# Gate weights of five experts repeated over partitions by DMA from a DRAM copy instead of TensorE, and two bias products side by side

## The chip, the cores and the metric

The kernel runs on the eight cores of one Trainium2 chip. Each image of the batch of four belongs to two cores; both compute everything up to the pair attention, and there each takes half of the tokens. The cores exchange nothing. The metric is the time of the slowest core on the device in microseconds, the median of several runs.

## The reference

A chain of seven stages on an image of 64 channels and 32 x 32 pixels, 1024 tokens: two layers of a four-directional selective scan, an involution, self-attention, a mixture of eight experts, pair attention with tanh, and a second mixture ("lattice"). Only the mixture of eight experts is touched by the change:

```python
logits = xt @ Wr + br
probs = jax.nn.softmax(logits, axis=-1)
top_p, top_idx = jax.lax.top_k(probs, TOP_K)          # 2 of 8 experts
weights = top_p / top_p.sum(axis=-1, keepdims=True)
...
h = jax.nn.gelu(jnp.einsum('end,edh->enh', xe, W1) + b1[:, None, :], approximate=False)
y = jnp.einsum('enh,ehd->end', h, W2) + b2[:, None, :]
...
out = (weights[:, :, None] * sel).sum(axis=1)
```

The kernel computes all eight experts for all tokens and multiplies by a gate weight that is zero where an expert wasn't chosen.

## The kernel before

Every engine has a program of its own, written out in the order in which it runs, and the engines wait for each other on counters (`flag`). There is no scheduler: what is written is the order.

Ahead of the experts VectorE computes the gate weights, TensorE transposes them into P_m, ScalarE copies them as three bf16 parts into `wT_parts` (96 partitions), and VectorE copies them plain, in float32, into eight partitions of `wT`, which is the buffer `u_col` in the traces (line 1321). `plain_wT` counts the two halves of that copy.

The expert stage is a loop over eight experts `e` and two halves `h` of 512 tokens. TensorE's program has four kinds of work in it:

- `spread_e(e, h)`: one bf16 product of `wT_parts` with a constant table `pick`, which repeats the gate weights of expert `e` over all 128 partitions, into `P_m`. It waits until VectorE is done with what stood there (`gate_out`).
- `up(e, h)`: four products of 512 columns into `P_b` and `P_c`, the first layer of the expert (256 hidden values; weights and tokens in two parts).
- `down(e, h)`: two float32 products, each with 64 columns of weights, the first into the upper and the second into the lower 64 partitions of `P_y` (`own[0]`, `own[1]`). The traces count four instructions for them. They add up over all experts.
- the bias product: 64 columns, eight rows (one for each expert, out of `wT`), into the upper half of `P_y`, one for each half `h`, inside expert `e == 1`.

One turn of the loop, a step below, is `spread_e(e + 1, h)`, `up(e + 2, h)`, `down(e, h)`; the last two experts have no `up` left, and the last no `spread_e`. ScalarE makes gelu out of `P_b` and `P_c` into `soft` (line 965). VectorE multiplies that by the repeated weights in `P_m` into `prod` or `state`, alternating by expert (line 1328, called the gate below); it waits for gelu, for the spread, and, from the third expert on, for the down of two experts earlier, which read the same buffer. Behind the last down VectorE adds both halves of `P_y` into `X` (line 1336), and the next norm begins from `X`.

SyncE's program issues all DMAs. In the scan stage it loads rows of `bc_store` in DRAM, each repeated over 64 partitions (line 477). Behind the scan it has one thing left, the store of the result.

Most matmuls are recorded by the helper `half` and so have one line, L1404; they are told apart by their tiles: `P_m<-wT_parts,pick` is a spread, `P_y<-prod` and `P_y<-state` of 64 columns are downs, `P_y<-u_col` is a bias product. L1794 is up.

Of the kernel before, what the change touches and what calls it, by code (L numbers as in the profile page):

```python
# [24 lines left out]
L = HW * HW  # L25
# [16 lines left out]
TB = L // 128  # L42
QB = 2 * MINE // 128
E2, H2, TOP2 = 8, 256, 2
UN = 32
E3, TOP3 = 16, 6
PAIR_STEPS = 8
# [89 lines left out]
def program(nc, x, entry_w, layer_w, shared_w, pick_w, select_w, out):  # L137

    ctx = ExitStack()
    with ctx:  # L140
# [6 lines left out]
        def flag(name, per=1):  # L147
            return Flag(ctx.enter_context(nc.semaphore(name)), per)
# [72 lines left out]
        wT = u_col  # L221
        b1g = sb("b1g", [128, 2 * E2])
        hidden, gated = soft, (prod, state)
        logit, weight = b_turned[:, 0, 0:TB * E3], b_turned[:, 0, TB * E3:2 * TB * E3]
        unmixed = sb("unmixed", [128, 2, 128])
        skips = unmixed[:, 0, :]
# [196 lines left out]
                self.banks = [slice(h * HALF, h * HALF + blocks * 64) for h in range(2)]  # L423

        top_expert, top_lat = Choice(0, TB, P_y), Choice(1, QB, P_c)
        w_mm, up_mm, gate_out, down_mm = (flag(n, 2 * E2) for n in ("w_mm", "up_mm", "gate_out", "down_mm"))
        up_gelu, plain_wT = flag("up_gelu", 4 * E2), flag("plain_wT", 2)
        ffn_out = flag("ffn_out", 4)
        mine = flag("mine", 4)
        PART_MINE, MINE_OUT, PART_XMINE, XMINE_OUT = range(1, 5)  # L430
# [16 lines left out]
        def _(sp):  # L447
# [13 lines left out]
            for t in range(LAYERS):  # L461
# [41 lines left out]
                def upper_du(kk):  # L503

                    sp.wait_ge(*spread(t, kk, 0, of_du=True))
                    sp.wait_ge(du_mm.sem, du_mm.at(t, kk + 2))
                    sp.dma_start(du_high[lower, kk % 2, :], du_high[upper, kk % 2, :]).then_inc(high_du.sem, 16)
# [5 lines left out]
                for i in range(4, LOADS):  # L513
                    load_rows(i)
                    kind, j = ROW_LOADS[i]
                    kk, m = divmod(j, MS)
                    if kind == "C" and m == MS - 2 and kk + 1 < KD:
                        spread_steps(kk + 1)
                    if kind == "B" and m == 1 and kk:
                        spread_du(kk)  # L520
                        upper_steps(kk)
                    if kind == "C" and m == 0 and kk:
                        upper_du(kk)
            sp.wait_ge(y_ready.sem, y_ready.at())
            sp.dma_start(out, result[:]).then_inc(stored.sem, 16)
            sp.wait_ge(stored.sem, 16)
# [493 lines left out]
        def _(dve):  # L1020
# [301 lines left out]
            for e in range(E2):  # L1322
                for h, part in enumerate(halves):
                    dve.wait_ge(up_gelu.sem, up_gelu.at(0, 4 * e + 2 * h + 2))
                    dve.wait_ge(w_mm.sem, w_mm.at(0, 2 * e + h + 1))
                    if e >= 2:
                        dve.wait_ge(down_mm.sem, down_mm.at(0, 2 * e + h - 3))
                    nc.vector.tensor_tensor(
                        gated[e % 2][:, :, part], hidden[:, 2 * (e % 2):2 * (e % 2) + 2, part],
                        P_m[:, part].unsqueeze(1).broadcast_to([128, 2, HALF]), ALU.mult).then_inc(gate_out.sem, 1)  # L1330
            for h, part in enumerate(halves):
                dve.wait_ge(down_mm.sem, down_mm.at(0, 2 * E2 - 1 + h))
                for j, hidden_rows in enumerate(own):
# [68 lines left out]
        def _(pe):  # L1402
            def half(out, lhsT, rhs, part, start=True, stop=True):
                return nc.tensor.matmul(out[:, part], lhsT, rhs[:, part], start=start, stop=stop)  # L1404
# [415 lines left out]
                    up(e, h)  # L1820
            for e in range(E2):
                for h in range(2):
                    if e + 1 < E2:
                        spread_e(e + 1, h)
                    if e + 2 < E2:
                        up(e + 2, h)
                    down(e, h)
                    if e == 1:

                        half(P_y[0:C], sw("b2"), wT[96:96 + E2], halves[h], start=False, stop=False)  # L1830


            norm_pe(n_add, X[:], ffn_out, 4, 0)
# [227 lines left out]
```

## Time and profile before

| | before |
|---|---|
| median of 3 runs | 682.14 us (681.07 to 682.91) |
| profiled execution | 681.08 us |
| its span on the slowest core (core 4) | 679.3 us |
| spans of the eight cores | 675.7 to 679.3 us |
| busy share of the span: TensorE, VectorE, ScalarE, GpSimd | 81%, 78%, 75%, 57% |
| expert stage on core 4, first spread to first add into X | 533.99 to 573.10 us |
| packets on the queue of SyncE's DMAs | 15888, 55.50 MB |

The span is the time from a core's first to its last instruction; the time of an execution holds a little more. The busy shares are averages over stages with different limits; in the expert stage GpSimd does nothing. Times in the rows below count from the start of the span of core 4. The busy time of a TensorE instruction overlaps that of its neighbours, so what it costs is the distance from its start to the next one's.

### The profile page before, as it was taken

The page shows a single profiled execution, that of the slowest core. Times are in us where ns is not written, and L with a number is a line of the kernel's source. Part 1 is how long each engine was busy: PE and PEld are TensorE (multiplying, and loading weights), DVE is VectorE, ACT ScalarE, POOL GpSimd, SP SyncE. Part 2 cuts the span into 40 slices and gives each one's busy share as a digit, 9 for nine tenths or more (in the row PEclk, how much of TensorE's full clock was granted, in tenths as well). Part 3 has the DMA queues.
Part 4 walks back from the last instruction along what each step waited for, and adds up shares of the span by engine and source line. Part 5 has one row for each costly group of instructions (what it writes and reads, how often), then busy time and mean ns, then how long its engine had stood idle before and what let it go on. Part 6 is the DMA issues. An engine that isn't in the chain of part 4 may idle for free.

```text
span 679.3 us, 7659 instructions; the slowest of 8 cores (675.7 to 679.3 us)
## 1 busy us (share of the span) xinstructions
PE 551.0 (81%) x2645; PEld 289.8 (43%) x2645; DVE 530.5 (78%) x545; ACT 510.2 (75%) x904; POOL 390.4 (57%) x192
## 2 busy tenths in 40 slices
PE   8968686859779797768785976988799798888986
PEld 3533443424333244343443532344497533433464
DVE  2879899998999477999899999934643545789655
ACT  5699898897993589989889799332374644899962
POOL 2499989989887058999998999642430100000000
PEclk9998787798899998989787889998799899999999
DMA  8654844746532005484573663100000000000000
GB/s 258 235 129 122 194 102 118 177 109 163 134 77 62 0 10 130 112 198 108 133 177 86 170 138 87 47 1 0 1 1 0 1 0 1 0 1 1 1 1 9
DMA packets 15927, 55.99 MB, mean 82 GB/s; under 512 B 3056, under 2 KB 3568, under 8 KB 15632
## 3 DMA queue, kind: packets, MB, share of 16 engines
q1 hardware_dynamic: 15888, 55.50, 32.4%
q8 instruction: 21, 0.34, 0.2%
q14 instruction: 18, 0.15, 0.1%
HBM read 44.87 MB, written 1.18 MB: 68 GB/s over the span
## 4 chain that ended last, share of the span: by engine, by line
PE 27%; ACT 24%; DVE 7%; issue 2%; POOL 1%; DMA 1%; SPq 0%; DVEq 0%; ACTq 0%; POOLq 0%
ACT fourth L782 8%; PE P_y L1404 4%; PE P_m L1519 2%; PE P_b L1519 2%; PE P_y L1767 2%; ACT P_b L805 2%; ACT delta L994 2%; ACT soft L994 2%; ACT P_m L805 2%; ACT spare L994 2%; ACT fourth L994 1%; PE P_m L1758 1%; PE P_b L1794 1%; PE P_c L1794 1%; PE P_m L1404 1%
## 5 line engine op out<-in xcount | busy, mean ns | idle before, releaser
L782 ACT ACTIVATE fourth<-padded,b_turned 128x128 f32<-128x128 f32 x480 | 147.6, 388 | 13.8 <-PE P_b L1519 13.6
L581 POOL TENSOR_TENSOR prod<-prod,spare 128x1024 f32<-128x1024 f32 x42 | 98.4, 2363 | 8.1 <-DVE prod L1113 7.9
L1519 PE MATMUL P_m<-shared_weights,fourth 128*128 128x128 f32 x256 | 46.5, 340 | 63.0 <-ACT fourth L782 62.9
L1404 PE MATMUL P_y<-state,shared_weights 128*64 128x512 f32 x288 | 78.3, 664 | 12.1 <-DVE state L1122 6.2
L1113 DVE TENSOR_TENSOR_SCAN prod<-spare,P_m 128x1024 f32<-128x1024 f32 x32 | 73.0, 2281 | 13.8 <-ACT spare L805 11.9
L1113 DVE TENSOR_TENSOR_SCAN state<-P_m,fourth 128x1024 f32<-128x1024 f32 x32 | 72.8, 2275 | 8.8 <-issue 3.2
L1519 PEld LDWEIGHTS P_m<-shared_weights,fourth 128*128 128x128 f32 x256 | 36.7, 173 | 89.0 <-ACT fourth L782 83.7
L1113 DVE TENSOR_TENSOR_SCAN prod<-spare,P_b 128x1024 f32<-128x1024 f32 x32 | 72.3, 2259 | 0.0
L1404 PE MATMUL P_y<-prod,shared_weights 128*64 128x512 f32 x288 | 71.1, 609 | 0.0
L1113 DVE TENSOR_TENSOR_SCAN state<-P_b,nrm 128x1024 f32<-128x1024 f32 x30 | 68.1, 2270 | 0.0
L1122 DVE TENSOR_TENSOR state<-state,P_c 128x1024 f32<-128x1024 f32 (+1 forms) x60 | 67.7, 1167 | 0.0
L581 POOL TENSOR_TENSOR prod<-prod,fourth 128x1024 f32<-128x1024 f32 x22 | 51.4, 2359 | 7.6 <-DVE prod L1113 7.5
L564 POOL TENSOR_TENSOR fourth<-soft,spare 128x1024 f32<-128x1024 f32 x20 | 47.3, 2365 | 2.1 <-DMA spare<-bc_store 1.2
L564 POOL TENSOR_TENSOR nrm<-soft,spare 128x1024 f32<-128x1024 f32 x20 | 47.3, 2366 | 2.0 <-DMA soft<-soft 2.0
L1519 PE MATMUL P_b<-shared_weights,fourth 128*128 128x128 f32 x256 | 46.2, 340 | 0.9 <-DVE state L1113 0.9
L805 ACT ACTIVATE P_m<-lqhk,A_neg 128x1024 f32<-128x1024 f32 x32 | 35.6, 1111 | 10.9 <-DVE prod L1113 10.8
L679 ACT ACTIVATE spare<-P_m 128x256 f32<-128x256 f32 (+2 forms) x16 | 6.5, 410 | 48.3 <-PE P_m L1665 27.4
L1519 PEld LDWEIGHTS P_b<-shared_weights,fourth 128*128 128x128 f32 x256 | 40.9, 181 | 1.8 <-DVE state L1113 1.8
L805 ACT ACTIVATE spare<-delta,A_neg 128x1024 f32<-128x1024 f32 x34 | 38.7, 1139 | 2.1 <-DVE prod L1113 2.1
L1404 PEld LDWEIGHTS P_y<-state,shared_weights 128*64 128x64 f32 x288 | 19.6, 151 | 46.0 <-issue 35.8
L1404 PEld LDWEIGHTS P_y<-prod,shared_weights 128*64 128x64 f32 x288 | 21.2, 141 | 42.2 <-issue 42.2
L805 ACT ACTIVATE spare<-lqhk,A_neg 128x1024 f32<-128x1024 f32 x32 | 36.5, 1141 | 0.0
(343 smaller groups left out, 1149.6 us busy)
## 6 DMA issues: line engine op xcount, KB each, us to landing
spare<-bc_store SPq DMA_DIRECT2D x94, 256.0 KB, 4.5
fourth<-bc_store SPq DMA_DIRECT2D x46, 256.0 KB, 4.4
soft<-soft SPq DMA_DIRECT2D x18, 256.0 KB, 5.2
shared_weights<-in_shared_w SPq DMA_DIRECT2D x1, 3892.0 KB, 24.0
lqhk<-delta SPq DMA_DIRECT2D x12, 256.0 KB, 6.1
delta<-delta SPq DMA_DIRECT2D x6, 256.0 KB, 5.8
delta<-in_pick_w SPq DMA_DIRECT2D x1, 1024.0 KB, 10.3
bc_store<-bc_rows SPq DMA_DIRECT2D x4, 256.0 KB, 3.0
```

The source lines that it names most:

```text
L564: nc.gpsimd.tensor_tensor(drives_of[dh], (du_high if dh else du_low)[:, kk % 2, :], slots[load % 3], ALU.mult).then_inc(drive_out.sem, 1)
L581: last = nc.gpsimd.tensor_tensor(place(pair, dh), place(pair, dh), slots[load % 3], ALU.mult)
L782: last = nc.scalar.activation(to, du, ACT.Identity, scale=b_turned[:, kk // 2, n:n + 1])
L805: nc.scalar.activation((kept_decays if kept else spread_decays)[dh], step_high[:, kk, :] if dh else step_low[:, kk % 2, :], ACT.Exp, scale ...
L994: nc.scalar.activation(sums[g % 4][:, :, 0:N], sums[g % 4][:, :, 0:N], ACT.Tanh).then_inc(pair_tanh.sem, 1)
L1113: nc.vector.tensor_tensor_scan(place(pair, dh)[:, back], decay[:, back], drive[:, back], 0.0, ALU.mult, ALU.add).then_inc(scanned.sem, 1)
L1122: return nc.vector.tensor_tensor(to, to, P_c[:, part], ALU.mult)
L1404: return nc.tensor.matmul(out[:, part], lhsT, rhs[:, part], start=start, stop=stop)
L1519: last = nc.tensor.transpose((P_m, P_b)[dh][:, b * 128:b * 128 + 128], turned_drive[:, dh, b * 128:b * 128 + 128], sw("ident"))
L1758: last = nc.tensor.transpose(P_m[:, j * 128:j * 128 + 128], expd[:, n % 2, j * 128:j * 128 + 128], sw("ident"))
L1767: last = nc.tensor.matmul(P_y[:, n * 128:n * 128 + 128], g_one[:, j, :], expd_T[:, n % 2, j * 128:j * 128 + 128], start=j == 0, stop=j == ...
L1794: last = nc.tensor.matmul((P_b, P_c)[r][:, halves[h]], w[:, (2 * e + r) * 128:(2 * e + r + 1) * 128], x_parts[:, h, :], start=i == 0, stop ...
```

## The change

The gate weights of the experts with `e` from 3 to 7 (`SPREAD = 3`) are no longer spread by TensorE. SyncE writes the eight plain rows to DRAM once VectorE has copied them (`gate_store`, 8 x 1024 float32), waits for that, and loads five of the rows back, each repeated over 128 partitions, into `delta` (four) and `fourth` (one), 512 KB each. VectorE's gate waits for its row's DMA in place of the spread and reads the weights from SBUF. The spreads of experts 0, 1 and 2 stay. The two bias products, one behind each half's down, both in the upper column half, move behind both downs of expert 1, next to each other, and the second goes to the lower column half.

```diff
+SPREAD = 3
...
+        gate_store = nc.dram_tensor("gate_store", (E2, L), F32, kind="Internal").ap()
+        gate_rows = [delta[:, e, :] for e in range(KD)] + [fourth[:, 1, :]]
...
-        w_mm, up_mm, gate_out, down_mm = (flag(n, 2 * E2) for n in ("w_mm", "up_mm", "gate_out", "down_mm"))
+        w_mm = flag("w_mm", 2 * SPREAD)
+        up_mm, gate_out, down_mm = (flag(n, 2 * E2) for n in ("up_mm", "gate_out", "down_mm"))
...
+        gates_written, gate_row = flag("gates_written", 16), [flag(f"gate_row_{e}", 16) for e in range(SPREAD, E2)]
...
+            sp.wait_ge(plain_wT.sem, plain_wT.at())
+            sp.dma_start(gate_store, wT[96:96 + E2]).then_inc(gates_written.sem, 16)
+            sp.wait_ge(gates_written.sem, gates_written.at())
+            for e in range(SPREAD, E2):
+                row = gate_store[e:e + 1, :].broadcast_to([128, L])
+                sp.dma_start(gate_rows[e - SPREAD], row).then_inc(gate_row[e - SPREAD].sem, 16)
             sp.wait_ge(y_ready.sem, y_ready.at())
...
-                    dve.wait_ge(w_mm.sem, w_mm.at(0, 2 * e + h + 1))
+                    if e >= SPREAD:
+                        dve.wait_ge(gate_row[e - SPREAD].sem, gate_row[e - SPREAD].at())
+                    else:
+                        dve.wait_ge(w_mm.sem, w_mm.at(0, 2 * e + h + 1))
+                    weights = gate_rows[e - SPREAD] if e >= SPREAD else P_m
...
-                        P_m[:, part].unsqueeze(1).broadcast_to([128, 2, HALF]), ALU.mult).then_inc(gate_out.sem, 1)
+                        weights[:, part].unsqueeze(1).broadcast_to([128, 2, HALF]), ALU.mult).then_inc(gate_out.sem, 1)
...
-                    if e + 1 < E2:
+                    if e + 1 < SPREAD:
                         spread_e(e + 1, h)
                     if e + 2 < E2:
                         up(e + 2, h)
                     down(e, h)
-                    if e == 1:
-
-                        half(P_y[0:C], sw("b2"), wT[96:96 + E2], halves[h], start=False, stop=False)
+                if e == 1:
+                    for h in range(2):
+                        half(P_y[own[h]], sw("b2"), wT[96:96 + E2], halves[h], start=False, stop=False)
```

On TensorE, at the end of expert 1 and the beginning of expert 2, there stood before (the second half's down, its bias product, the spread for expert 3, the up of expert 4, a down of expert 2; the first bias product stands in the same way behind the down of the first half):

```order
L1404 MATMUL P_y<-state,shared_weights 64x512 [waits gate_out]
L1404 MATMUL P_y<-state,shared_weights 64x512
L1404 MATMUL P_y<-u_col,shared_weights 64x512
L1404 MATMUL P_m<-wT_parts,pick 128x512 [waits gate_out]
L1794 MATMUL P_b<-x_parts,pick_bc 128x512 [waits up_gelu]
L1794 MATMUL P_b<-x_parts,parts 128x512
L1794 MATMUL P_c<-x_parts,pick_bc 128x512
L1794 MATMUL P_c<-x_parts,parts 128x512
L1404 MATMUL P_y<-prod,shared_weights 64x512 [waits gate_out]
L1404 MATMUL P_y<-prod,shared_weights 64x512
```

And at the same place of the changed program:

```order
L1419 MATMUL P_y<-state,shared_weights 64x512 [waits gate_out]
L1419 MATMUL P_y<-state,shared_weights 64x512
L1419 MATMUL P_y<-u_col,shared_weights 64x512 x2
L1809 MATMUL P_b<-x_parts,pick_bc 128x512 [waits up_gelu]
L1809 MATMUL P_b<-x_parts,parts 128x512
L1809 MATMUL P_c<-x_parts,pick_bc 128x512
L1809 MATMUL P_c<-x_parts,parts 128x512
L1419 MATMUL P_y<-prod,shared_weights 64x512 [waits gate_out]
L1419 MATMUL P_y<-prod,shared_weights 64x512
```

Both bias products now stand together, and an up follows a product of 64 columns directly, with no spread between.

At the end of the stage TensorE's program had before, from the last up's down on (then the downs of experts 6 and 7, in `prod` and `state`, with the two spreads for expert 7):

```order
L1404 MATMUL P_y<-state,shared_weights 64x512 [waits gate_out]
L1404 MATMUL P_y<-state,shared_weights 64x512
L1404 MATMUL P_m<-wT_parts,pick 128x512 [waits gate_out]
L1404 MATMUL P_y<-prod,shared_weights 64x512 [waits gate_out]
L1404 MATMUL P_y<-prod,shared_weights 64x512
L1404 MATMUL P_m<-wT_parts,pick 128x512 [waits gate_out]
L1404 MATMUL P_y<-prod,shared_weights 64x512 [waits gate_out]
L1404 MATMUL P_y<-prod,shared_weights 64x512
L1404 MATMUL P_y<-state,shared_weights 64x512 [waits gate_out]
L1404 MATMUL P_y<-state,shared_weights 64x512
L1404 MATMUL P_y<-state,shared_weights 64x512 [waits gate_out]
L1404 MATMUL P_y<-state,shared_weights 64x512
```

It has now:

```order
L1419 MATMUL P_y<-state,shared_weights 64x512 [waits gate_out]
L1419 MATMUL P_y<-state,shared_weights 64x512
L1419 MATMUL P_y<-prod,shared_weights 64x512 [waits gate_out]
L1419 MATMUL P_y<-prod,shared_weights 64x512
L1419 MATMUL P_y<-prod,shared_weights 64x512 [waits gate_out]
L1419 MATMUL P_y<-prod,shared_weights 64x512
L1419 MATMUL P_y<-state,shared_weights 64x512 [waits gate_out]
L1419 MATMUL P_y<-state,shared_weights 64x512
L1419 MATMUL P_y<-state,shared_weights 64x512 [waits gate_out]
L1419 MATMUL P_y<-state,shared_weights 64x512
```

The last ten instructions are all downs.

On SyncE the end of the program was two loads of the scan and the store of the result; in the changed program the store of the weights and five loads stand between them:

```order
L482 DMA spare<-bc_store 64x1024 [waits shared_half]
L482 DMA spare<-bc_store 64x1024
L530 DMA gate_store<-u_col 8x1024 [waits plain_wT]
L534 DMA delta<-gate_store 128x1024 [waits gates_written]
L534 DMA delta<-gate_store 128x1024 x3
L534 DMA fourth<-gate_store 128x1024
L536 DMA out<-result 128x256 [waits y_ready]
```

The only issue that the new ones stand ahead of is that of the result.

## Rows read from the trace of the kernel before

**Rows 1.** The cores: span and mean granted clock of TensorE.

```profile
core 4: 679.3 us, clock 0.922
```

**Rows 2.** Windows: us; busy us of PE, PEld, DVE, ACT, POOL; PEclk; DMA share, GB/s.

```profile
544.85:551.38 6.53, 6.53 (x24) 2.32 (x23) 2.44 (x2) 2.90 (x5) 0.00 (x0) 1.00 0.00 0
551.38:569.46 18.08, 18.08 (x73) 7.76 (x73) 9.77 (x8) 9.76 (x16) 0.00 (x0) 1.00 0.00 0
569.46:573.10 3.64, 3.64 (x18) 1.15 (x18) 2.45 (x3) 1.65 (x2) 0.00 (x0) 1.00 0.02 5
```

**Rows 3.** Timeline, TensorE's matmuls in one step: start us, us, instruction.

```profile
553.64 0.39 PE L1404 MATMUL P_m<-wT_parts,pick 96*128 96x512 bf16 x1
...
554.10 0.39 PE L1794 MATMUL P_b<-x_parts,parts 128*128 128x512 f32 x1
554.33 0.40 PE L1794 MATMUL P_c<-x_parts,pick_bc 128*128 128x512 f32 x1
...
554.89 1.08 PE L1404 MATMUL P_y<-prod,shared_weights 128*64 128x512 f32 x4
555.90 0.39 PE L1404 MATMUL P_m<-wT_parts,pick 96*128 96x512 bf16 x1
```

**Rows 4.** Timeline, weight loads at the end of that step [idle before <-releaser].

```profile
555.90 0.10 PEld L1404 LDWEIGHTS P_m<-wT_parts,pick 96*128 96x128 bf16 x1 [0.81 <-DVE state L1328]
```

**Rows 5.** Timeline, an up that starts with nothing ahead of it.

```profile
539.28 0.19 PEld L1794 LDWEIGHTS P_b<-x_parts,pick_bc 128*128 128x128 f32 x1 [0.83 <-ACT soft L965]
...
539.62 0.40 PE L1794 MATMUL P_b<-x_parts,parts 128*128 128x512 f32 x1
```

**Rows 6.** Timeline, the first bias product and the spread behind it.

```profile
547.12 1.07 PE L1404 MATMUL P_y<-u_col,shared_weights 8*64 8x512 f32 x2
548.12 0.39 PE L1404 MATMUL P_m<-wT_parts,pick 96*128 96x512 bf16 x1
```

**Rows 7.** Timeline, the tail: the last downs and the add into X.

```profile
568.45 1.08 PE L1404 MATMUL P_y<-state,shared_weights 128*64 128x512 f32 x4
...
571.11 1.08 PE L1404 MATMUL P_y<-prod,shared_weights 128*64 128x512 f32 x4
572.02 1.89 PE L1404 MATMUL P_y<-state,shared_weights 128*64 128x512 f32 x8
573.10 2.84 DVE L1336 TENSOR_TENSOR X<-X,P_y 64x512 f32<-64x512 f32 x4 [0.60 <-PE P_y L1404]
```

**Rows 8.** Timeline, weight loads in the scan stage: 64 columns, 128 columns, 64 columns.

```profile
309.32 0.14 PEld L1404 LDWEIGHTS P_y<-prod,shared_weights 128*64 128x64 f32 x2 [0.29 <-issue]
309.75 0.14 PEld L1404 LDWEIGHTS P_y<-prod,shared_weights 128*64 128x64 f32 x2 [0.29 <-issue]
...
311.13 0.29 PEld L1404 LDWEIGHTS P_c<-parts,pick_bc 64*128 64x128 f32 x2 [0.81 <-issue]
311.79 0.19 PEld L1562 LDWEIGHTS P_y<-shared_weights,zeros 128*64 128x64 f32 x2 [0.37 <-issue]
```

**Rows 9.** Lines of gate and gelu: ns min/median/max, first and last start.

```profile
L1328 DVE TENSOR_TENSOR prod<-soft,P_m x8: 1220/1221/1222, 537.7 to 567.7; 128x1024 f32<-128x1024 f32 x8
L965 ACT ACTIVATE soft<-P_b,b1g x16: 687/687/690, 536.4 to 568.6; 128x512 f32<-128x512 f32 x16
L965 ACT ACTIVATE soft<-P_c,b1g x16: 678/680/696, 537.0 to 569.1; 128x512 f32<-128x512 f32 x16
```

**Rows 10.** Timeline of VectorE: the plain copies, and a gate of Rows 3's step.

```profile
533.14 1.31 DVE L1321 COPY u_col<-P_m 8x512 f32<-8x512 f32 x2 [0.75 <-PE P_m L1689]
...
554.12 1.22 DVE L1328 TENSOR_TENSOR state<-soft,P_m 128x1024 f32<-128x1024 f32 x1 [1.04 <-PE P_m L1404]
```

**Rows 11.** Line 477, row loads of 256 KB in the scan stage: issue to landing.

```profile
DMA to landing us min/median/max: 3.4/4.4/6.8
```

**Rows 12.** DMA: SyncE's queue (packets, MB, share of 16 engines) and stores to DRAM.

```profile
q1 hardware_dynamic: 15888, 55.50, 32.4%
...
bc_store<-bc_rows SPq DMA_DIRECT2D x4, 256.0 KB, 3.0
```

## The prediction

> **What bounds the kernel now.** I looked first at the cores: the slowest of the eight is core 4, with a span of 679.3 us [rows 1]; the cores exchange nothing, so its own chain decides. The profiled execution took 681.08 us, 1.8 us more than its span and 1.06 us below the median of the three runs (682.14 us). I make the sum against the span and apply the difference to the median.
>
> Next the windows over the expert stage. In the three stretches from 544.85 to 573.10 us the busy time of TensorE equals the length of the stretch, at full granted clock (2.4 GHz), while VectorE and ScalarE are busy for half of it, at most two thirds, and the DMA engines move almost nothing [rows 2]. So TensorE sets the pace here, and what counts is not how long an instruction is but how far apart the starts of its neighbours are. The stage ends where VectorE begins to add P_y into X, at 573.10 us [rows 7]; everything behind that is a chain through X, so an earlier 573.10 should be an earlier end.
>
> Then the timeline of TensorE inside one step, which is one expert and one half: spread (one bf16 product into P_m), up (four products), down (two products side by side in the two column halves of the array, four instructions). A step lasts 2.26 us, from 553.64 to 555.90: 1.25 us from the spread to the down at 554.89, 1.01 us for the down [rows 3]. The waits written ahead of the spread cost nothing: the gate on VectorE that it waits for ends at 554.12 + 1.22 = 555.34 us, before TensorE gets to 555.90 [rows 3, 10].
>
> **The bias products.** Alone, one bias product (two instructions, eight rows, 64 columns) takes 1.00 us, from 547.12 to 548.12 [rows 6]. A down takes 1.01 us for twice as many instructions, because its two products go to different column halves and run together [rows 3]. The changed kernel puts the second bias product into the other column half and the other bank of P_y, so the pair should cost as much as a down: one of the two 1.00 us disappears. Upper bound of the gain 1.00. Lower bound: nothing overlaps. In a chain of such products two instructions, one for each column half, follow the last two by 0.43 us, 309.32 to 309.75 [rows 8]; so one alone takes 0.43, a single bias product is 2 x 0.43 and 0.14 more, and the pair would be 4 x 0.43 + 0.14 = 1.86. Then 0.14 is left of the gain. I take 1.00: that the partners stream different data through the same rows of the array is true of the down too.
>
> **The spreads that go, steps with an up.** Ten spreads are removed; eight of them stand ahead of an up and behind a down or a bias product (e = 2 to 5 in the loop, two halves each). Here I choose against the obvious price. Two products of an up stand 0.23 us apart, 554.10 to 554.33, and a spread has as many columns, so one would write 8 x 0.23. But the weight loads say otherwise: the load of the spread starts only at 555.90, after 0.81 us in which nothing was loaded, at the moment the down is over [rows 4]. Whoever comes first behind a down pays for its load in the open. Today that is the spread, and the first weights of the up are loaded under it: spread and first up product together take 0.46 us, 553.64 to 554.10 [rows 3]. Without the spread the up pays. What that costs is seen where an up starts with nothing ahead of it: its load starts at 539.28, the second product at 539.62, 0.34 us for load and first product [rows 5]. So a step gains 0.46 - 0.34 = 0.12 us, and becomes 2.14. Eight steps: 0.96 us. Bounds: if all 0.19 us that this load is busy [rows 5] lie open, 0.46 - 0.19 - 0.23 = 0.04 a step, 0.32 in all; if the load is hidden, 0.23 a step, 1.84. The scan stage has the same change of shape, 64 columns to 128, without a spread: two products of 512 columns and their loads stand between 311.13 and 311.79, 0.66 us [rows 8]; less 2 x 0.23, 0.20 remain for the first load and the change back, and a change back costs 0.10 in our step (554.33 + 2 x 0.23 = 554.79 to 554.89 [rows 3]). That leaves 0.10, near the 0.34 - 0.23 = 0.11 of the cold up and far from 0 and 0.19, so 0.12 a step stands.
>
> A rule of the Trainium skill says the opposite: in "TensorE: Matmul & The Clock Gate", Part 2 (What happens when you issue a matmul), TensorE's queue pulls a weight load ahead of matmuls in flight when it goes to the background weights. By it the load of the up would hide under the down and the eight steps would give 1.84; the row with 0.81 us of no loads speaks against it, and for "TensorEngine Tiling", Key Properties, by which a change of the tiling mode drains the engine.
>
> **The spreads that go, tail.** The last two stand between downs with no up. From the down at 568.45 to the first down of the last expert at 572.02 is 3.57 us [rows 7]. A down directly behind a down is cheaper still, since nothing changes shape: 0.91 from 571.11 to 572.02 [rows 7], and 0.86 (2 x 0.43 [rows 8]) when the chain goes on. The new distance is 0.91 + 0.86 + 0.86 = 2.63: gain 0.94. Bounds: 0.54 if each costs 1.01 as in a step, 0.99 if all cost 0.86. The gates keep up: the last gelu pair starts with the down at 568.45 or about 0.1 behind it, takes 0.69 + 0.68, the gate 1.22 [rows 9], 2.7 in all; the last down comes 2.63 + 0.86 = 3.49 behind.
>
> **What is added.** SyncE's queue has nothing left but the store of the result, so the new issues hold up nobody on it. The copies of the weights end at 533.14 + 1.31 = 534.45 us [rows 10]. A store to DRAM landed 3.0 us after its issue for 256 KB [rows 12]; here it is 32 KB, and I keep 3.0 plus 0.5 for the issue: rows start at 538. A row's 512 KB are 128 packets, eight per engine; a packet took 0.324 x 16 x 679.3 / 15888 = 0.22 us [rows 12], so a row takes 1.8 us after a first landing of 4.4 (6.8 at worst) [rows 11]: 542.4, then to about 550 for the last (544.8 and 552 at worst). Needed are they much later. With the bias gain, the third expert's first up starts at 551.38 - 1.00 = 550.38, and steps of 2.14 put the first down that uses a DMA row at 550.38 + 4.28 + 1.13 = 555.8, its gate 1.3 earlier, 554.5; the last row is needed by 569.1 - 1.2 = 567.9. Cover of 10 us and more for every row: cost zero. The gate's operand moves from PSUM to SBUF; at 1.22 us in a step of 2.14 its price is hidden, whatever it is. It also no longer waits for a spread, so it runs ahead and is stopped only by the buffer of two experts back.
>
> **Sum.** 1.00 + 0.96 + 0.94 = 2.90 us. Bounds 0.14 + 0.32 + 0.54 = 1.0 and 1.00 + 1.84 + 0.99 = 3.8. The profile would give 678.2, the median 682.14 - 2.90 = 679.2 us.
>
> **Rivals.** (a) The load hides under the down: 0.88 more, 678.4. Against it the 0.81 us [rows 4]. (This is the case of the first page named above.) (b) The load lies fully open: 0.64 less, 679.9; for it the 0.19 us, against it the 0.34 [rows 5]. (c) The bias products don't overlap: 0.86 less, 680.1; for it that no row shows two eight-row products side by side, against it the down. The change then does half of what its name says. (d) The rows come late and the gate waits for DMA where it waited for a spread; VectorE's queue, the down behind it and X behind that stand still. It turns the sign when the last row lands later than 567.9 + 2.9 = 570.8, and costs over 0.3% (2.05 us; less is about what a measurement of this kernel can't tell from no change) from 572.8. Five rows would have to take 7.0 us each instead of 1.8. If each waited for the one before with the worst landing, 6.8, the last would be there at 538 + 34 = 572.0: 1.2 us slower than now, 683.3; at 8.0 each, 578, it is 7.2 slower, 689.3. Against it: nothing else uses the DMA engines here, and copies overlapped in the scan.
>
> **Chances and range.** Forecast 0.66 (range of its own 678.2 to 680.2, the spread of the three runs, some 0.9 to either side), (a) 0.10, (b) 0.10, (c) 0.09, (d) 0.05, of which 0.03 beyond 0.3%. The limit lies at 682.14 - 2.05 = 680.1. The forecast passes it in some 85 of 100 cases (0.56), (a) always (0.10), (b) and (c) about evenly (0.05 and 0.04): 0.75 faster, 0.22 same, 0.03 slower. The range goes from (a) less 0.8 for the spread of runs, 677.6, to (c) plus 1.1, 681.2.
>
> **What would show it.** The start of adding into X 2.9 us earlier; steps of 2.14 us behind the second expert, with 0.34 from the up's first load to its second product; four bias instructions in 1.0 us; downs 0.86 to 0.91 apart at the end; the last row landed before 555. It is wrong if VectorE waits for a DMA in the stage, if the steps are 2.03 or 2.22, or if the four bias instructions take 1.9.

## The result, and the profile after

The changed kernel takes 678.69 us in the median of 7 runs (677.51 to 679.14), the one before 681.36 us beside it (680.35 to 683.64). The ratio is 0.9958, 95% interval 0.9943 to 0.9973: 1.8 to 3.9 us faster, 0.4%. The forecast was 679.2. Ratios here and below leave out executions that ran some per cent longer with a lower granted clock on one die; the medians are of all runs.

The profiled execution took 679.05 us; its slowest core is now another one (compare [rows 1]). The cores of the changed kernel:

```profile
core 0: 671.3 us, clock 0.934
core 1: 672.7 us, clock 0.929
core 2: 677.3 us, clock 0.934
core 3: 675.4 us, clock 0.926
...
core 7: 670.9 us, clock 0.929
```

The cores differ by 6 us, though all do the same work, because they reach the expert stage at different times: the plain copies of the gate weights start between 527.7 and 533.7 us in this execution. Which core is slowest, and by how much, changes from run to run, and medians of the whole move by 1 us with it. So I use two lengths that hardly depend on it: the **stage**, from the start of the first down to the start of the first add into X, and the **rest**, from there to the end of the core's span. The stage is the same on all eight cores of these two executions within 0.02 us: 31.52 us before, 28.61 us after. The difference is 2.91 us; the sum said 2.90.

The timeline of TensorE on core 2, changed kernel, answers to [rows 6, 3]: the four bias instructions, and one step.

```profile
549.71 1.07 PE L1419 MATMUL P_y<-u_col,shared_weights 8*64 8x512 f32 x4
550.71 0.50 PE L1809 MATMUL P_b<-x_parts,pick_bc 128*128 128x512 f32 x1
...
552.85 0.50 PE L1809 MATMUL P_b<-x_parts,pick_bc 128*128 128x512 f32 x1
553.19 0.39 PE L1809 MATMUL P_b<-x_parts,parts 128*128 128x512 f32 x1
...
553.98 1.08 PE L1419 MATMUL P_y<-prod,shared_weights 128*64 128x512 f32 x4
554.99 0.50 PE L1809 MATMUL P_b<-x_parts,pick_bc 128*128 128x512 f32 x1
```

Read the starts: both bias products take 1.00 us (549.71 to 550.71), as one alone did. A step takes 2.14 us (552.85 to 554.99) in place of 2.26, and 0.34 us lie between the up's first and second product. The weight loads there answer to [rows 4]:

```profile
554.99 0.19 PEld L1809 LDWEIGHTS P_b<-x_parts,pick_bc 128*128 128x128 f32 x1 [0.81 <-ACT soft L976]
555.10 0.19 PEld L1809 LDWEIGHTS P_b<-x_parts,parts 128*128 128x128 f32 x1
```

The up now stands where the spread stood and waits just as long: nothing is loaded for 0.81 us, while the down runs. The releaser that the line names is not what held the load. By the program this up waits for the gelu of two steps earlier, whose second half was over at 552.53 + 0.68 = 553.21 us:

```profile
552.53 0.68 ACT L976 ACTIVATE soft<-P_c,b1g 128x512 f32<-128x512 f32 x1
```

The tail, with VectorE's add, answers to [rows 7]:

```profile
566.82 1.08 PE L1419 MATMUL P_y<-state,shared_weights 128*64 128x512 f32 x4
567.73 1.89 PE L1419 MATMUL P_y<-prod,shared_weights 128*64 128x512 f32 x8
569.45 1.89 PE L1419 MATMUL P_y<-state,shared_weights 128*64 128x512 f32 x8
570.52 2.84 DVE L1351 TENSOR_TENSOR X<-X,P_y 64x512 f32<-64x512 f32 x4 [1.07 <-PE P_y L1419]
```

From the last up's down to the last expert's first down it is 2.63 us (566.82 to 569.45), 3.57 before. On VectorE the gates (compare [rows 10]) no longer wait for TensorE's spread but for the gelu of ScalarE, and the first two that use a row (merged into one line, `state<-soft,delta`) wait for nothing:

```profile
547.93 1.22 DVE L1343 TENSOR_TENSOR prod<-soft,P_m 128x1024 f32<-128x1024 f32 x1 [1.04 <-PE P_m L1419]
549.07 2.35 DVE L1343 TENSOR_TENSOR state<-soft,delta 128x1024 f32<-128x1024 f32 x2
553.25 1.23 DVE L1343 TENSOR_TENSOR prod<-soft,delta 128x1024 f32<-128x1024 f32 x1 [1.83 <-ACT soft L976]
```

SyncE's issues (start, us), and then, in the view of the line of the row loads, the time to landing (compare [rows 11]):

```profile
535.29 0.35 SPq L530 DMA_DIRECT2D gate_store<-u_col  x1
537.10 2.36 SPq L534 DMA_DIRECT2D delta<-gate_store  x4
539.50 1.22 SPq L534 DMA_DIRECT2D fourth<-gate_store  x1
```

```profile
DMA to landing us min/median/max: 7.4/10.8/11.8
```

The rows land 7.4 to 11.8 us after their issue, the first at 537.10 + 7.4 = 544.5 and the last at 539.50 + 11.8 = 551.3 us. The first gate that reads one starts at 549.07. No gate waits for DMA on any core.

Behind the stage part of the gain is lost. The **rest** is 106.1 to 106.3 us on six cores before and 106.7 on two (median 106.2); after, it is 106.6 to 106.8 on all eight (median 106.7). The windows show where: the first is the 3.6 us from the norm's first product on in the kernel before (core 4), the second the same stretch of the changed kernel (core 2). Columns as in [rows 2].

```profile
576.00:579.60 3.60, 3.12 (x12) 2.03 (x12) 0.43 (x1) 2.40 (x6) 0.00 (x0) 1.00 0.00 0
```

```profile
573.40:577.00 3.60, 3.58 (x10) 2.60 (x11) 0.19 (x1) 1.89 (x5) 0.00 (x0) 0.61 0.00 0
```

The granted clock has gone from 1.00, which is 2.4 GHz, to 0.61 in the mean, part of the stretch at 1.2 GHz. Four products of the norm's variance that took 1.13 us now take 2.08; before (core 4), then after (core 2):

```profile
576.00 1.13 PE L1665 MATMUL P_m<-X,shared_weights 128*128 128x256 f32 x4 [2.09 <-DVE X L1336]
577.17 1.13 PE L1669 MATMUL P_b<-spare,shared_weights 128*128 128x256 f32 x4
```

```profile
573.42 1.33 PE L1680 MATMUL P_m<-X,shared_weights 128*128 128x256 f32 x4 [2.09 <-DVE X L1351]
574.59 2.08 PE L1684 MATMUL P_b<-spare,shared_weights 128*128 128x256 f32 x4
```

The whole loss lies inside this norm. From its first product to the first product that uses its output it is 580.15 - 576.00 = 4.15 us before and 578.14 - 573.42 = 4.72 after:

```profile
580.15 1.13 PE L1836 MATMUL P_b<-zgate,shared_weights 128*128 128x512 f32 x2 [0.99 <-DVE zgate L1161]
```

```profile
578.14 1.13 PE L1851 MATMUL P_b<-zgate,shared_weights 128*128 128x512 f32 x2
```

So the balance is 2.9 us from the stage, less about 0.5 behind it: 2.4, inside the interval. My theory for the stage is that of the prediction. For the 0.5 us it is the clock behind the 2.09 us in which TensorE is idle; the rival is something else behind the stage.

### The profile page after: what moved, and what is told of

Same layout as the page of the kernel before. It is cut to its first block, busy times and chain, and to the rows that moved or that the text cites. A ratio compares the mean times of both kernels' runs of the same rounds, so it can differ in the third digit from the quotient of the medians.

```text
span 677.3 us, 7645 instructions; the slowest of 8 cores (670.9 to 677.3 us)
## 1 busy us (share of the span) xinstructions
PE 544.9 (80%) x2635; PEld 285.9 (42%) x2635; DVE 529.2 (78%) x545; ACT 511.2 (75%) x904; POOL 390.5 (58%) x192
## 4 chain that ended last, share of the span: by engine, by line
PE 26%; ACT 23%; DVE 8%; issue 2%; POOL 1%; DMA 1%; SPq 0%; DVEq 0%; ACTq 0%; POOLq 0%
ACT fourth L793 7%; PE P_y L1419 4%; PE P_m L1534 2%; PE P_b L1534 2%; PE P_y L1782 2%; ACT P_b L816 2%; DVE prod L1124 2%; ACT delta L1005 2%; ACT soft L1005 2%; ACT spare L1005 2%; ACT fourth L1005 1%; PE P_b L1809 1%; ACT P_m L816 1%; PE P_m L1773 1%; PE P_c L1809 1%
## 5 line engine op out<-in xcount | busy, mean ns | idle before, releaser
L1419 PE MATMUL P_y<-state,shared_weights 128*64 128x512 f32 x288 | 76.4, 650 | 11.1 <-DVE state L1133 8.0
L1419 PE MATMUL P_y<-prod,shared_weights 128*64 128x512 f32 x288 | 69.3, 597 | 0.0
L1534 PE MATMUL P_b<-shared_weights,fourth 128*128 128x128 f32 x256 | 44.5, 332 | 0.9 <-DVE state L1124 0.9
```

Of the source, the lines that this page charges most:

```text
L1534: last = nc.tensor.transpose((P_m, P_b)[dh][:, b * 128:b * 128 + 128], turned_drive[:, dh, b * 128:b * 128 + 128], sw("ident"))
```

## The experiments

Times of the whole below are medians; a ratio is to the kernel before on the same chip. Stage and rest come from the one profiled execution of each run; a rest is good to 0.1 us, since the spans have one decimal.

| run | median us | ratio, 95% interval | stage us | rest us (median) |
|---|---|---|---|---|
| before | 681.36 | 1 | 31.52 | 106.2 |
| after | 678.69 | 0.9958 (0.9943 to 0.9973) | 28.61 | 106.7 |
| e1_bias_only | 680.45 | 0.9985 (0.9969 to 1.0001) | 30.52 to 30.59 | 106.2 |
| e2_rows_only | 680.10 | 0.9974 (0.9959 to 0.9990) | 29.61 | 107.0 |
| e3_bias_same_half | 680.60 | 0.9989 (0.9972 to 1.0006) | 29.46 | 106.8 |
| e4_spread_behind_up | 683.42 | 1.0021 (1.0008 to 1.0035) | 32.61 to 32.68 | 106.8 |
| e5_up_pairs | 679.46 | 0.9960 (0.9930 to 0.9990) | 27.19 to 27.21 | 106.2 |
| e6_spread1 | 679.67 | 0.9959 (0.9940 to 0.9977) | 28.20 to 30.82 | 106.6 |
| e7_spread0 | 683.32 | 1.0023 (1.0006 to 1.0039) | 28.20 to 30.83 | 106.2 |
| e8_warm_gap | 679.13 | 0.9967 (0.9954 to 0.9979) | 28.61 to 28.64 | 107.0 |
| e9_pairs_warm | 677.47 | 0.9940 (0.9929 to 0.9952) | 27.18 to 27.21 | 107.0 |
| e10_pairs_warm2 | 677.76 | 0.9948 (0.9932 to 0.9964) | 26.54 to 26.61 | 107.0 |
| e11_warm4 | 679.18 | 0.9945 (0.9928 to 0.9961) | 28.61 to 28.64 | 106.2 |
| e12_pairs2_warm4 | 676.20 | 0.9919 (0.9904 to 0.9934) | 26.60 to 26.61 | 106.2 |

### The two parts alone

**e1_bias_only** is the kernel before with the bias products moved; **e2_rows_only** is the changed kernel with them as before:

```diff
-                if e == 1:
-                    for h in range(2):
-                        half(P_y[own[h]], sw("b2"), wT[96:96 + E2], halves[h], start=False, stop=False)
+                    if e == 1:
+                        half(P_y[0:C], sw("b2"), wT[96:96 + E2], halves[h], start=False, stop=False)
```

> The kernel before with only the two bias products moved next to each other, the second in the lower column half. Theory (two products in two column halves run together): the four bias instructions take 1.00 us in place of 2 x 1.00, the add into X begins 1.0 us earlier, the median is 1.0 us (0.15%) below the kernel before. Rival (they do not overlap): the four instructions take 1.86 us, the median is 0.14 us below.

> The change with the bias products left where they were. Theory (the up's first weights pay in the open what the spread paid): steps of 2.14 us with an up, 2.63 us from the last up's down to the first down of the last expert, together 1.9 us less than before. Rival (a spread is worth its columns, 0.23 us each, and the load hides): steps of 2.03 us, together 2.8 us less.

Measured: the stage is shorter by 0.93 (three cores) to 1.00 us (five) with the bias products alone and by 1.91 with the rows alone; 1.00 + 1.91 = 2.91, so the parts add up. Why three cores gained 0.07 less is not shown. In the medians neither can be told from the other, which is what 1 us against a spread of 2 us gives.

### Does the other column half make the bias pair cheap?

**e3_bias_same_half**: the changed kernel, both bias products in one column half. (Both then go to the upper half, as in the kernel before, but next to each other.)

```diff
-                        half(P_y[own[h]], sw("b2"), wT[96:96 + E2], halves[h], start=False, stop=False)
+                        half(P_y[own[0]], sw("b2"), wT[96:96 + E2], halves[h], start=False, stop=False)
```

> The changed kernel with both bias products next to each other, but both in the upper column half. Theory (the column halves make the gain): the four bias instructions take 1.86 us and not 1.00, so it is 0.86 us slower than the changed kernel and 2.0 us faster than before. Rival (standing together makes the gain, since the array changes its shape less often): 1.00 us for the four, as fast as the changed kernel.

```profile
551.77 1.93 PE L1419 MATMUL P_y<-u_col,shared_weights 8*64 8x512 f32 x4
553.63 0.50 PE L1809 MATMUL P_b<-x_parts,pick_bc 128*128 128x512 f32 x1
```

The timeline of TensorE shows the pair at 1.86 us (551.77 to 553.63), the prediction's price for no overlap, and the stage grew by 0.85. So it is the other half that saves the time, not that the two products stand together.

### Who pays for the load behind a down?

**e4_spread_behind_up**: the kernel before, with each spread moved behind the up of its step.

```diff
-                    if e + 1 < E2:
-                        spread_e(e + 1, h)
                     if e + 2 < E2:
                         up(e + 2, h)
+                    if e + 1 < E2:
+                        spread_e(e + 1, h)
                     down(e, h)
```

> The kernel before with each spread moved behind the up of its step, so that the up comes first behind a down. No work is added or taken away. Theory (whoever comes first behind a down loads its weights in the open, 0.04 us for a spread, 0.11 for an up): first load to second up product 0.34 us, the spread then 0.23, steps of 2.37 us in place of 2.26; twelve steps, 1.2 to 1.3 us slower than before. Rival (a spread simply costs 0.12 us wherever it stands): steps of 2.26 us, as fast as before.

One step of it on core 0:

```profile
554.27 0.50 PE L1794 MATMUL P_b<-x_parts,pick_bc 128*128 128x512 f32 x1
554.61 0.39 PE L1794 MATMUL P_b<-x_parts,parts 128*128 128x512 f32 x1
...
555.30 0.39 PE L1404 MATMUL P_m<-wT_parts,pick 96*128 96x512 bf16 x1
555.62 1.08 PE L1404 MATMUL P_y<-prod,shared_weights 128*64 128x512 f32 x4
556.63 0.50 PE L1794 MATMUL P_b<-x_parts,pick_bc 128*128 128x512 f32 x1
```

With the spread out of the way the up's first product takes 0.34 us (554.27 to 554.61), as after the change, and the step 2.36 us (554.27 to 556.63). So a spread costs 0.22 us behind an up and only 0.12 in front of it, where the up's first load is hidden under it. The stage grew by 1.09 to 1.16 us. That is 11 x 0.10 = 1.1: of the twelve steps the first lies ahead of the first down, where the stage as measured here begins.

**e5_up_pairs** goes the other way: the changed kernel with both ups of an expert ahead of its two downs, for experts 2 to 5. The array then changes shape (128 columns for an up, 64 for a down) half as often.

```diff
             for e in range(E2):
+                if e >= 2 and e + 2 < E2:
+                    for h in range(2):
+                        up(e + 2, h)
                 for h in range(2):
...
-                    if e + 2 < E2:
+                    if e + 2 < E2 and e < 2:
                         up(e + 2, h)
                     down(e, h)
```

> The changed kernel with the two ups of an expert next to each other and then its two downs, for e = 2 to 5: four changes of shape each way in place of eight. Theory (the change of shape is what is paid between down and up): the second up starts with its weights loaded and the second down follows the first in 0.91 us or less, so 0.11 + 0.10 + 0.15 = 0.36 us less for a pair of steps, 3.9 us in place of 4.28; four pairs, 1.3 to 1.4 us less than the changed kernel. Rival (no such price, TensorE is simply full): two steps take 4.28 us, as fast as the changed kernel.

```profile
551.78 0.50 PE L1809 MATMUL P_b<-x_parts,pick_bc 128*128 128x512 f32 x1
552.12 0.39 PE L1809 MATMUL P_b<-x_parts,parts 128*128 128x512 f32 x1
...
552.81 0.39 PE L1809 MATMUL P_b<-x_parts,pick_bc 128*128 128x512 f32 x1
553.04 0.39 PE L1809 MATMUL P_b<-x_parts,parts 128*128 128x512 f32 x1
...
553.82 1.94 PE L1419 MATMUL P_y<-state,shared_weights 128*64 128x512 f32 x8
555.69 0.50 PE L1809 MATMUL P_b<-x_parts,pick_bc 128*128 128x512 f32 x1
```

Two steps together take 3.91 us (551.78 to 555.69), against 2 x 2.14 = 4.28. The first up behind the downs has its 0.34, the second 0.23 (552.81 to 553.04). A change from down to up and back thus costs 0.37 us; four of them are saved, and the stage is 1.42 us shorter. That it is the shape, and not something else in which ups and downs differ, is argued: no run changes the shape alone. The median of the whole doesn't show the gain. Its interval (0.9930 to 0.9990) is 4 us wide; in the profiled execution, for one, the slowest core began its copies at 537.1 us, 3 us later than any core of the changed kernel's.

### When do the rows come too late?

**e6_spread1** and **e7_spread0** load the rows of more experts (seven and all eight). e7 has no spread left, so the two waits that stood in the first spread now stand ahead of the bias products.

```diff
-SPREAD = 3
+SPREAD = 1
...
-        gate_rows = [delta[:, e, :] for e in range(KD)] + [fourth[:, 1, :]]
+        gate_rows = [delta[:, e, :] for e in range(KD)] + [fourth[:, i, :] for i in range(1, 4)]
```

> The changed kernel with the spreads of experts 1 and 2 replaced by DMA rows too (seven rows, SPREAD = 1). Theory (a row is free as long as it lands before its down minus a gate): the first row lands about 544.5 us, the gate of expert 1 waits for it by some 3.5 us, but its down at 546.2 does not; four more spreads at 0.12 us are gone, 0.4 to 0.5 us less than the changed kernel. Rival (the late row is passed on): each gate from expert 1 on is late and the stage ends 1 us or more later than in the changed kernel.

> No spread at all: all eight experts by DMA rows. This tests rival (d). Theory: row 0 lands about 544.5 us, the first gate, at 538.2 in the changed kernel, waits for it for 6 us, VectorE idles on a DMA, the first down moves from 541.9 to 546 and everything behind it; less the six more spreads that are gone (0.7 us and 0.2 for the first two) the stage ends 2 to 4 us later than in the changed kernel, about as long as before the change. Rival (the buffers swallow the wait): no later than the changed kernel.

With seven rows the stage is 28.20 to 28.25 us on four cores, about 0.4 less than with five, but 28.6 to 30.8 on the other four. On core 5, VectorE and then TensorE:

```profile
545.70 2.36 DVE L1343 TENSOR_TENSOR state<-soft,delta 128x1024 f32<-128x1024 f32 x2 [6.89 <-DMA delta<-gate_store]
...
546.98 1.08 PE L1419 MATMUL P_y<-state,shared_weights 128*64 128x512 f32 x4 [2.52 <-DVE state L1343]
```

The gate waits 6.89 us for its row, and TensorE stands still for 2.52 us. The row took 7.7 us to land, and it was issued late: 3.7 us behind the issue of the store, where it is 1.8 in the changed kernel (535.29 to 537.10). It is the first row that is late, not the last. With all eight rows every core waits 5.9 to 8.6 us at the first gate, ahead of the first down and so ahead of the stage; from the first up to the add it is 36.6 to 41.6 us, against 35.0 to 36.0 with five rows, and the whole is slower than before. This is rival (d), reached by asking for the first row earlier: VectorE was ready for it at 545.70 - 6.89 = 538.81, 5.9 us behind the start of the copies on that core (532.87), where the changed kernel asks 15.4 us behind it (549.07, copies at 533.72).

### Where do 0.5 us go behind the stage?

**e8_warm_gap**: the changed kernel with seven products that nobody reads behind the last down. **e11_warm4**: four of them.

```diff
-            norm_pe(n_add, X[:], ffn_out, 4, 0)
+            norm_pe(n_add, X[:], ffn_out, 4, 0, warm=7, bank=P_c)
```

> Seven products that nobody reads are put on TensorE behind the last down, so that it is busy while VectorE adds the experts' sum into X. Theory: the 0.5 us that the changed kernel gives back behind the stage comes from the granted clock, which falls to 0.61 in the 3.6 us behind that idle stretch; then the clock stays at 1.00 there, the four variance products of the norm take 1.1 us in place of 2.1, and the time from the first add into X to the end of a core goes from a median of 106.7 us back to 106.2. Rival: the 0.5 us is something else behind the stage (how cores wait for each other); then the clock rises but 106.7 stays. The stage itself (first down to first add) stays at 28.6 us by both. Whole time: about 0.5 us under the changed kernel's 678.7 by the theory, no change by the rival.

> As the run with seven products over the gap, but four: there each took 0.47 us and the last ended 0.97 us after the norm could have begun. Four take 1.9 us and end before the norm may begin. Theory: the clock behind the stage stays at 1.00 on all cores as with seven, nothing is late, and the time from the first add into X to the end of a core is 106.1 us, 0.6 us under the changed kernel's 106.7; the stage stays at 28.6 us. Rival: four are too few to hold the clock and 106.7 stays.

The timeline of TensorE, e8 on core 0, then e11 on core 3:

```profile
571.09 3.29 PE L1430 MATMUL P_c<-shared_weights 128*128 128x256 f32 x14
574.22 1.03 PE L1680 MATMUL P_m<-X,shared_weights 128*128 128x256 f32 x4
575.28 1.13 PE L1684 MATMUL P_b<-spare,shared_weights 128*128 128x256 f32 x4
```

```profile
574.08 1.99 PE L1430 MATMUL P_c<-shared_weights 128*128 128x256 f32 x8
576.24 1.13 PE L1680 MATMUL P_m<-X,shared_weights 128*128 128x256 f32 x4 [0.16 <-DVE X L1351]
577.41 1.13 PE L1684 MATMUL P_b<-spare,shared_weights 128*128 128x256 f32 x4
```

And the windows of e11 on the same core:

```profile
576.24:579.84 3.60, 3.12 (x12) 2.03 (x12) 0.42 (x1) 2.40 (x6) 0.00 (x0) 1.00 0.00 0
```

With seven the clock stays at 1.00 on all cores and the variance products are back at 1.13 us, but I had sized the products wrongly: they last until 574.22, while the four adds into X (from 570.35, 2.84 us) are over at 573.19. The norm starts about 1 us late, and the rest grew to 107.0. With four they end in time: the clock is 1.00 and the rest 106.1 to 106.2 on all eight cores, 0.5 less than in the changed kernel. The rest and the clock go together everywhere: of the 88 cores of the eleven kernels in which the norm isn't held up, 48 kept a clock of 1.00 in the 3.6 us behind the adds, with a rest of 106.1 to 106.3 us, and 40 didn't (0.53 to 0.75), with 106.6 to 107.3. So the theory holds and the rival falls. The median of e11 doesn't show the 0.5 (679.18 here, 678.69 then); its ratio, 0.9945 against 0.9958, is no more than in line.

TensorE's clock falls on all cores of the changed kernel and of e2, on two cores before, and on none of e1 and e5, although the idle stretch ahead of it is 2.09 us in all of these and the engine was busy without a gap, at 1.00, in the 20 us before that. Neither the length of the stretch nor the work before it tells these apart, but the moment does. Take the time from the last rise of the clock to 1.00, ahead of the experts, to the norm's first product (on core 1 of the changed kernel 525.80 to 568.92, 43.1 us). The clock was kept at 41.1 to 41.7 us (e5 and one core of e4), fell at 42.7 to 44.3 (five cores of the changed kernel, and cores of e2, e3 and e6) and was kept again at 44.7 to 46.00 (before, e1, one core of e6). The changed kernel's other three cores, at 36.3 to 36.9 us, fell as well. Sorted by this time, the 72 cores of the nine kernels without products in the stretch show no exception, though one edge is sharp: of two cores of the kernel before, one kept the clock at 46.00 and one lost it at 46.02. So the 0.5 us is not a price of the shorter stage as such: e5's is shorter still and pays none, and e4's is longer than that of the kernel before and lost the clock on seven cores. Six of e11's eight cores stood at times at which the clock fell without products, and kept it. Why these times and not others stays open.

### The version that follows

**e9_pairs_warm** is e5 and e8 together. **e10_pairs_warm2** adds expert 2's row (`SPREAD = 2`, six rows) and pairs the ups of expert 3 too. **e12_pairs2_warm4** is e10 with four products in place of seven.

```diff
-SPREAD = 3
+SPREAD = 2
...
-                if e >= 2 and e + 2 < E2:
+                if e >= 1 and e + 2 < E2:
...
-            norm_pe(n_add, X[:], ffn_out, 4, 0, warm=7, bank=P_c)
+            norm_pe(n_add, X[:], ffn_out, 4, 0, warm=4, bank=P_c)
```

> The two ups of an expert ahead of its two downs (experts from the third on) and the products over the gap, together. If the two gains are independent: stage 27.2 us, from the first add into X to the end 106.2, so 1.4 + 0.5 = 1.9 us under the changed kernel, about 676.8. Rival: with the ups in pairs the clock behind the stage behaves in another way already, and the products give nothing: 106.7 stays or is 106.2 without them, 677.3.

> As the one before, and the third expert's weights come by DMA too (six rows), with its neighbour's ups also in a pair. If the sixth row is in time everywhere: two more spreads gone (2 x 0.12) and one more pair (0.36): stage 26.6 us. Rival: the rows, now six on each core and the first needed some 1.2 us earlier, come late on some cores, as the seven rows did (0.6 to 2.6 us on two cores); then the slowest core gains nothing over the run before or loses up to 2 us.

> The run with six rows and pairs, with four products over the gap in place of seven. Stage 26.6 us; from the first add into X to the end 106.1 us in place of 107.0. So 2.0 + 0.6 = 2.6 us under the changed kernel for equal times up to the stage, some 676 to 677 us for the median. Rival: the pairs alone hold the clock (as they did without any products), so 106.1 comes with or without the four products; this run can't tell that apart, the run with pairs alone already showed 106.2.

The stages came as added up: 27.2 us (e9) and 26.6 (e10, e12) on all cores. e9's rest is 107.0, with seven products as late as in e8; its rival was nearer, since e5 had 106.2 without any. e10's stage is 0.6 shorter than e9's, but its median is no lower (677.76, 677.47). The sixth row is in time: only one core of e12 waits for DMA at all, 1.2 us on VectorE, and its stage is 26.61 like the others'. e12 takes 676.20 us, ratio 0.9919 (0.9904 to 0.9934): 5.5 us faster than before (682.09 beside it) by the ratio, and its interval doesn't touch that of the changed kernel. By the traces it is 31.52 - 26.60 = 4.92 us, inside the interval.

## Why the prediction was right, point by point

- **TensorE's chain sets the stage.** Right: 2.91 us less in the chain of starts is 2.91 us earlier at the add, on every core.
- **Bias products, 1.00.** Right: 1.00 in the trace, 0.93 to 1.00 less in the stage alone (e1), and the bound without overlap came out as worked (1.86, e3).
- **Spreads ahead of an up, 0.12 each and not 0.23.** Right: steps of 2.14, load and first product 0.34. e4 shows the mechanism: the same spread costs 0.22 where it hides no load. Rival (a) would have given steps of 2.03; in the changed kernel no step came to that, and 0.81 us without a load stands ahead of each. So the pull-ahead of weight loads that the Trainium skill describes ("TensorE: Matmul & The Clock Gate", Part 2) did not happen here between a down and an up. The drain at a change of mode that the Trainium skill names ("TensorEngine Tiling", Key Properties) agrees with the 0.81 us, and e5 gives a price for a change there and back, 0.37 us. That the shape is the cause is argued, not shown alone.
- **Tail, 0.94.** Right: 3.57 to 2.63. The sum of the three terms, 2.90, and the 2.91 agree within 0.01.
- **Rows hidden, cost zero.** The result is right, the durations were off both ways. The loads were issued at 537.1, not 538, since the store held them up for 1.8 us and not the 3.5 that I took from [rows 12]; but the first took 7.4 us to land, where I carried over 4.4, 6.8 at worst, from loads of half the size [rows 11]. The last landed at 551.3, between my 550 and my worst case of 552. What I priced in (d) was the last row. The tight one is the first: it landed at 544.5 and was read at 549.07, and e6 shows that it is the first to be missed.
- **Not foreseen: 0.5 us given back behind the stage.** I let everything behind the add move up unchanged. The granted clock there is not a constant of the program: the kernel before kept 1.00 on six of eight cores, the changed one on none. The forecast of 679.2 holds all the same, because 0.5 us is less than what the medians move by themselves. That the median came out at 678.69, below the forecast, is luck: the kernel before took 681.36 us beside it, 0.8 less than the 682.14 that I started from, and the gain, 2.4 by the traces, is smaller than my 2.90. Had the sum been only 2 us, it would have been a quarter of it.

## What to carry to other kernels

On an engine that is never idle, price a removed instruction by the distance between the starts of its neighbours, and ask whose load it was hiding: here what stood first behind a change of tile shape paid for it. Group work of one shape, so that the shape changes less often; here that was worth 1.4 us in the stage, where ten removed instructions were worth 1.9. Behind a stage whose length changed, look at the granted clock of what comes next, and fill an idle stretch only with as much as ends before the real work is ready.

## What the hardware showed that was not expected

- The granted clock behind an idle stretch of 2.09 us came out at 1.00 (32 of 72 cores) or at 0.53 to 0.75 (40), with TensorE busy without a gap ahead of it in either case; what went with it was the time since the clock's last rise. Products in that stretch held it at 1.00 on all 16 cores of e8 and e11, 1.9 us of them in e11. The eight cores of e12 say less, since e5 with its pairs kept 1.00 without products.
- Row loads of 512 KB, each from one row of 4 KB in DRAM repeated over 128 partitions, landed 7.4 to 11.8 us after issue on core 2, on others from 3.9 us on; loads of 256 KB in the scan took 3.4 to 6.8 [rows 11]. The first of the five took 7.2 to 7.4 us on four cores of that execution, 3.9 to 4.3 on the other four.
- A gate that reads its weights from SBUF takes as long as from PSUM: 1218 to 1227 ns against 1220 to 1222.
- Two products of eight rows each, with different moving data, run together in the two column halves as well as two of 128 rows: 1.00 us for four instructions, 1.86 in the same half.
